# Masked cross-attention: the mask moved from the context to the key product and the value copies, the value bias as one bf16 matmul

## The edit

The context is no longer multiplied by the mask: the key and the value are projected from it as loaded. VectorE's key operation, which read `mask * bias + product`, now reads `(product + bias) * mask`. ScalarE copies the value bank in two halves, each scaled by a column of the mask (the mask transposed once by TensorE at the start). The two fp32 bias matmuls of a batch become one bf16 matmul over the whole bank with a stationary operand of ones; its moving operand holds the bias as three bf16 terms in three rows, split on GpSimd in the prologue and put in place by three more transfers. The tile `exprT` moves into space that another tile has left.

```diff
         out_b = sb("out_b", [P, L])
-        bv0 = sb("bv0", [P, C])
+        bv3 = sb("bv3", [P, C], BF16)
+        ones16 = sb("ones16", [P, P], BF16)
+        mask_cols = sb("mask_cols", [P, KL, B])
+        bv_nat = sb("bv_nat", [16, C // 16])
+        bv_parts = sb("bv_parts", [16, 3, C // 16], BF16)
         bqk = sb("bqk", [P, 2])
...
         x_b = [sb(f"x_b{k}", [P, L]) for k in range(2)]
-        ctx_m = [sb(f"ctx_m{k}", [P, L])[:] for k in range(2)]
+        ctx_b = [sb(f"ctx_b{k}", [P, L])[:] for k in range(2)]
         mask_b = [sb(f"mask_b{k}", [P, L]) for k in range(NC)]
...
         QS = ring(3, "w_raw", [P, GRP, L], BF16)
-        ctx_m += ring(NC - 2, "w_raw", [P, L])
+        ctx_b += ring(NC - 2, "w_raw", [P, L])
 
...
         nm_rows = inside("w_int2", [P, L], BF16)[0:6 * GRP, :]
+        exprT = inside("w_int2", [P, P])
 
...
         best_e = sb("best_e", [P, TOPK])
-        exprT = sb("exprT", [P, P])
 
...
                     pe.transpose(banks[0][:, n * P:(n + 1) * P], small_raw[:, n, :], ident[:])
+                pe.wait_ge(s("mask_rows_in"), 16)
+                for k in range(KL):
+                    pe.transpose(banks[0][:, 3 * P + k * B:3 * P + (k + 1) * B], mask_rows[:, k * P:(k + 1) * P], ident[0:B, 0:B])
                 for n in range(2):
...
                 if b == 0 and half == 0:
-                    pe.wait_ge(s("b6_loaded"), 16 * 2 * NT)
+                    pe.wait_ge(s("b6_loaded"), 16 * (2 * NT + 3))
                     pe.wait_ge(s("w_T_taken"), 4)
...
                     pe.wait_ge(s("w_T_taken"), 7)
-                pe.wait_ge(s("ctx_m_ready"), b + 1)
+                pe.wait_ge(s(f"ctx{b % NC}_loaded"), 32 * (b // NC + 1))
                 pe.wait_ge(s("xn2_ready"), b + 1)
                 take6("qk", b)
-                pe.matmul(X6[:, L:2 * L], wqkvT[:, 1, :], ctx_m[b % NC], start=True, stop=True)
+                pe.matmul(X6[:, L:2 * L], wqkvT[:, 1, :], ctx_b[b % NC], start=True, stop=True)
                 pe.matmul(X6[:, 0:L], wqkvT[:, 0, :], xn2, start=True, stop=True).then_inc(s("qk_bank_ready"), 1)
...
                     pe.wait_ge(s("w_T_taken"), 7)
-                    pe.wait_ge(s("genes_in"), 32)
-                pe.wait_ge(s("ctx_m_ready"), b + 1)
+                    pe.wait_ge(s("genes_in"), 16)
+                pe.wait_ge(s(f"ctx{b % NC}_loaded"), 32 * (b // NC + 1))
                 take7("v", b)
+                pe.matmul(X7[:, 0:KL * C], ones16[:], bv3[:].unsqueeze(1).broadcast_to([P, KL, C]), start=True, stop=False)
                 for sh in range(KL):
                     cols = slice(sh * P, (sh + 1) * P)
-                    pe.matmul(X7[:, cols], ctx_m[b % NC][:, cols], wqkvT[:, 2, :], start=True, stop=False)
-                    mm = pe.matmul(X7[:, cols], mask_b[b % NC][:, cols], bv0[:], start=False, stop=True)
+                    mm = pe.matmul(X7[:, cols], ctx_b[b % NC][:, cols], wqkvT[:, 2, :], start=False, stop=(sh == KL - 1))
                 mm.then_inc(s("v_bank_ready"), 1)
...
                 take7("down_up", b)
-                pe.matmul(X7[:], exprT[:], wduT[:], start=True, stop=True).then_inc(s("down_up_filled"), 1)
+                pe.matmul(X7[:], exprT, wduT[:], start=True, stop=True).then_inc(s("down_up_filled"), 1)
 
...
                 sp.dma_start(bias_nat[:, n, :], b.rearrange("(p n) -> p n", p=16)).then_inc(s("bias_in"), 16)
+            sp.dma_start(bv_nat[:], a["bv"].rearrange("(p n) -> p n", p=16)).then_inc(s("bias_in"), 16)
             sp.dma_start(mask_rows[:], a["mask"].rearrange("b o l -> (b o) l")).then_inc(s("mask_rows_in"), 16)
...
                 sp.dma_start(bqk[:, n:n + 1], src.rearrange("(p o) -> p o", o=1)).then_inc(s("small_in"), 16)
-            sp.wait_ge(s("genes_clear"), 1)
-            sp.dma_start(bv0[0:1, :], a["bv"].rearrange("(o n) -> o n", o=1)).then_inc(s("genes_in"), 16)
             sp.dma_start(genes[:], a["genes"].rearrange("(k p) c -> p k c", p=P)).then_inc(s("genes_in"), 16)
...
                             s("b6_loaded"), 16)
+                for r in range(3):
+                    sp.dma_start(bv3[r:r + 1, :], bv_parts[:, r, :]).then_inc(s("b6_loaded"), 16)
 
...
                     sp.wait_ge(s("x6_free"), turn6["qk", b - NC])
-                sp.dma_start(ctx_m[k], a["ctx"][b]).then_inc(s(f"ctx{k}_loaded"), 16)
+                sp.dma_start(ctx_b[k], a["ctx"][b]).then_inc(s(f"ctx{k}_loaded"), 16)
                 sp.dma_start(mask_b[k][:], bass.AP(a["mask"].tensor, b * L, [[0, P], [1, L]])).then_inc(
...
             pool.drain().then_inc(s("ident_ready"), 1)
-            pool.memset(bv0[:], 0.0)
-            pool.drain().then_inc(s("genes_clear"), 1)
             pool.wait_ge(s("toep_row_in"), 32)
...
                 pool.memset(b6[:], 0.0)
+                pool.memset(bv3[:], 0.0)
+                pool.memset(ones16[:], 1.0)
                 pool.drain()
...
             def split_bias():
-                pool.wait_ge(s("bias_in"), 32)
+                pool.wait_ge(s("bias_in"), 48)
                 pool.wait_ge(s("gammas_ready"), 1)
                 for n in range(2):
                     pool.tensor_scalar(bias_nat[:, n, :], bias_nat[:, n, :], inv_gammas[0:16, n:n + 1], 1.0, ALU.mult, ALU.mult)
                 pool.drain()
                 split3(pool, bias_nat[:], bias_nat[:], [bias_parts[:, n] for n in range(3)])
+                split3(pool, bv_nat[:], bv_nat[:], [bv_parts[:, n] for n in range(3)])
                 pool.drain().then_inc(s("bias_parts_ready"), 1)
...
                 normalise(b, x2[:, b % 6, :], xn2, MEAN2, RSTD2, 1.0, LN_EPS, "xn2_ready")
-
-            def mask_context(b):
-                if not live(b):
-                    return
-                k = b % NC
-                pool.wait_ge(s(f"ctx{k}_loaded"), 32 * (b // NC + 1))
-                pool.tensor_tensor(ctx_m[k], ctx_m[k], mask_b[k][:], ALU.mult).then_inc(s("ctx_m_ready"), 1)
 
...
                 split_qk(m - 5)
-                mask_context(m - 4)
                 add_attention(m - 9)
...
                 normalise_x3(m - 9)
-                mask_context(m - 4)
                 split_maxima(m - 7)
...
                 act.activation(wqkvT[:, 1:3, :].rearrange("p n c -> p (n c)"), banks[0][:, P:3 * P], ACT.Copy)
+                act.activation(mask_cols[:].rearrange("p k b -> p (k b)"), banks[0][:, 3 * P:3 * P + KL * B], ACT.Copy)
                 act.wait_ge(s("clear_act"), 1)
...
                     act.wait_ge(s("o_ready"), 4 * (b - 1))
-                act.activation(v_aug[b % 2][:, :, :, 0:HD], X7[:, 0:L].rearrange("p (k h d) -> p k h d", h=H, d=HD), ACT.Copy
-                               ).then_inc(s("x7_free"), 1)
+                for k in range(KL):
+                    mm = act.activation(v_aug[b % 2][:, k, :, 0:HD], X7[:, k * C:(k + 1) * C].rearrange("p (h d) -> p h d", d=HD),
+                                        ACT.Copy, scale=mask_cols[:, k, b:b + 1])
+                mm.then_inc(s("x7_free"), 1)
 
...
                 act.wait_ge(s("expr_filled"), b + 1)
-                act.activation(exprT[:], X7[:, 0:P], ACT.Copy).then_inc(s("x7_free"), 1)
+                act.activation(exprT, X7[:, 0:P], ACT.Copy).then_inc(s("x7_free"), 1)
 
...
                     dve.wait_ge(s("qk_parts_ready"), b)
-                dve.scalar_tensor_tensor(qk[:, 1, :], mask_b[k][:], bqk[:, 1:2], X6[:, L:2 * L], ALU.mult, ALU.add)
+                dve.scalar_tensor_tensor(qk[:, 1, :], X6[:, L:2 * L], bqk[:, 1:2], mask_b[k][:], ALU.add, ALU.mult)
                 dve.scalar_tensor_tensor(qk[:, 0, :], X6[:, 0:L], bqk[:, 0:1], mask_b[k][:], ALU.add, ALU.mult
```

## The computation

```python
x = x + _L0_xattn_ref(ctx, ctx, _layernorm(x), ssm_kernel, D, 8)      # long convolution per head
x = x + _L0_ffn_ref(_layernorm(x), gate_w, gate_b, val_w, val_b, out_w, out_b)
x = x + _L1_xattn_ref(_layernorm(x), ctx, mask, mask, Wq, bq, Wk, bk, Wv, bv)
x = x + _L1_ffn_ref(_layernorm(x), Wc, temperature, genes, Wd, Wu, norm_w, scale)

def _L1_xattn_ref(target, source, target_mask, source_mask, Wq, bq, Wk, bk, Wv, bv):
    q = jnp.einsum('oc,bct->bot', Wq, target) + bq[None, :, None]
    k = jnp.einsum('oc,bcs->bos', Wk, source) + bk[None, :, None]
    v = jnp.einsum('oc,bcs->bos', Wv, source) + bv[None, :, None]
    ...                                      # 16 heads of 8 channels
    mask = target_mask[:, :, :, None] * source_mask[:, :, None, :]
    dot = mask * dot - (1.0 - mask) * NEG
    amap = softmax(dot, axis=-1) * mask
    out = jnp.einsum('bhts,bhds->bhdt', amap, v)
```

## The kernel as it stood

| | |
|---|---|
| median of three runs | 587.97 us (579.98 to 594.42) |
| span of the profiled execution (its own time) | 582.0 us |
| PE, TensorE matmul | busy 465.4 us, 80% |
| PEld, TensorE weight load | busy 262.6 us, 45% |
| DVE, VectorE | busy 453.5 us, 78% |
| ACT, ScalarE | busy 348.9 us, 60% |
| POOL, GpSimd | busy 386.9 us, 66% |
| mean granted TensorE clock | 0.934 |
| chain that ended last, by engine | PE 26%, issue 19%, POOL 17%, POOLq 12%, DVE 9%, ACT 8%, DMA 5% |

### One profiled run, no edit

How to read it: one execution, slowest core, us unless ns; L and a number is a source line. 1 busy time by engine, 2 the same in 40 slices (tenths; PEclk the granted TensorE clock), 3 DMA queues, 4 the chain that set the end, 5 groups by cost and what they waited for, 6 DMA issues and landing times.

```text
span 582.0 us, 11323 instructions
## 1 busy us (share of the span) xinstructions
PE 465.4 (80%) x3633; PEld 262.6 (45%) x3633; DVE 453.5 (78%) x885; ACT 348.9 (60%) x590; POOL 386.9 (66%) x703
## 2 busy tenths in 40 slices
PE   1786599986977988889889899898988888787442
PEld 1565487765854544444444444444444333332110
DVE  4586489987769978789798898898989887873451
ACT  1469533332121678677788778888876776676331
POOL 6467489998887867677778788786665752342232
PEclk9989899999879999999899999999999988997765
DMA  6970101102560247366463564546645773311100
GB/s 194 359 183 23 47 28 29 28 1 62 82 125 19 80 78 150 95 108 138 92 110 101 97 147 103 100 126 127 130 121 113 138 144 76 54 29 32 48 9 18
DMA packets 93807, 54.48 MB, mean 94 GB/s; under 512 B 16483, under 2 KB 93476, under 8 KB 93750
## 3 DMA queue, kind: packets, MB, share of 16 engines
q1 hardware_dynamic: 93750, 53.78, 41.6%
HBM read 35.84 MB, written 17.42 MB: 92 GB/s over the span
## 4 chain that ended last, share of the span: by engine, by line
PE 26%; issue 19%; POOL 17%; POOLq 12%; DVE 9%; ACT 8%; DMA 5%; SPq 3%; ACTq 1%; DVEq 0%
PE pair L276 6%; PE bank L494 5%; ACT cT L1307 3%; POOL kv L940 3%; POOL w_raw L1017 3%; DVE w_int L1653 3%; POOLq L968 3%; POOLq L966 2%; PE pair L481 2%; POOLq L42 2%; PE bank L386 2%; PE pair L465 2%; DMA w_raw<-w_int 2%; DMA yT<-in_x 2%; POOL w_int L45 2%
## 5 line engine op out<-in xcount | busy, mean ns | idle before, releaser
L1653 DVE TENSOR_REDUCE w_int<-pair 128x4 f32<-128x1024 f32 x128 | 155.2, 1213 | 32.9 <-PE pair L465 31.9
L1307 ACT ACTIVATE cT<-pair 128x1024 f32<-128x1024 f32 x128 | 131.0, 1023 | 39.6 <-PE pair L481 37.2
L276 PE MATMUL pair<-kv,toep 128*128 128x256 f32 x384 | 101.6, 410 | 11.9 <-POOL kv L940 8.4
L276 PEld LDWEIGHTS pair<-kv,toep 128*128 128x128 f32 x384 | 75.2, 205 | 28.4 <-POOL kv L940 8.8
L940 POOL TENSOR_TENSOR kv<-cT 128x512 f32<-128x512 f32 x64 | 66.3, 1041 | 18.5 <-PE pair L276 11.9
L481 PE MATMUL pair<-w_raw,KS 57*128 57x256 bf16 x512 | 51.6, 281 | 33.4 <-ACT cT L1307 24.2
L494 PE MATMUL bank<-cT,v_aug 128*32 128x256 f32 x1024 | 73.2, 406 | 0.2 <-ACT qT L1315 0.2
L1478 DVE TENSOR_TENSOR prod<-pair,qT 128x512 f32<-128x512 f32 x64 | 43.8, 684 | 23.6 <-PE pair L276 22.8
L465 PE MATMUL pair<-KS,w_raw 54*128 54x256 bf16 x512 | 50.8, 277 | 11.4 <-DVE w_int L1653 11.2
L481 PEld LDWEIGHTS pair<-w_raw,KS 57*128 57x128 bf16 x512 | 17.0, 95 | 72.5 <-ACT cT L1307 54.0
L1256 ACT ACTIVATE w_raw<-bank,st 128x512 f32<-128x512 f32 x32 | 22.0, 687 | 40.8 <-PE bank L387 40.7
(11 more groups left out here) (168 smaller groups left out, 950.3 us busy)
## 6 DMA issues: line engine op xcount, KB each, us to landing
w_raw<-scr_q SPq DMA_DIRECT2D x32, 192.0 KB
KS<-scr_k SPq DMA_DIRECT2D x32, 192.0 KB
scr_q<-w_int SPq DMA_DIRECT2D x16, 192.0 KB, 2.4
scr_k<-w_int SPq DMA_DIRECT2D x16, 192.0 KB, 2.6
scr_o<-qT SPq DMA_DIRECT2D x64, 36.0 KB
yT<-in_x SPq DMA_DIRECT2D x4, 512.0 KB, 7.4
ctx_all<-in_ctx SPq DMA_DIRECT2D x4, 512.0 KB, 7.9
x_b<-in_x SPq DMA_DIRECT2D x16, 128.0 KB, 4.7
```

The lines of the kernel that those rows point to most:

```text
L276: mm = pe.matmul(bank[:, lh * n:(lh + 1) * n], toep[:, h, (lh - sh) * P:(lh - sh + 1) * P], rhs[:, sh, :], start=(sh == 0), stop=(sh == lh))
L1307: act.activation(probs[g % 4].rearrange("p j l -> p (j l)"), SC[:], ACT.Exp).then_inc(s("scores_free"), 1)
L1653: dve.tensor_reduce(neg_max[:, :, 2 * g:2 * g + 2].rearrange("p t j -> p j t"), M[:].rearrange("p (j t s) -> p j t s", t=KL, s=L), AX.X, A ...
```

## A guess before measuring

It took GpSimd as nearly full while later convolution units run, then TensorE, VectorE and ScalarE handing work round. -2.8 - 1 - 2 + 1 + 0.5 gave about -4.3 us, 583.7 us; it said 583.5 us, range 574 to 592.

## Timing with the edit

The kernel now needs 0.93% less time.

The changed kernel took 580.49 us (median of 20 runs, 574.51 to 585.07) against 586.76 us (20 runs) for the kernel before: a ratio of 0.9907, with a 95% interval from 0.9884 to 0.993. By the ratio the change gains 5.5 us (the two medians lie 6.3 us apart).

A forecast was written before the change was run, and what follows sets the result against it.

The forecast's parts named there:

- The product in the turns with convolution units: Turns from about 104 to 190 us: GpSimd's context product stands on the chain; 4 x 0.7 = 2.8 us gained, at most 3.5.
- The product in the later turns: Later turns, GpSimd has slack: removing the product mostly lengthens its wait; about 0.1 us a turn remains, 1 us gained.
- The bias matmul: TensorE, end of a turn: one bf16 matmul saves 0.23 us a batch or little more, some 4 us; half counted, 2 us.
- ScalarE's copies: Value copied in two halves: 0.16 us more a batch, bank freed later; 2.6 us for 16, of which 1 us lost counts.
- The prologue: At the start: bias split, two fills, three short transfers and two transposes on otherwise waiting engines; 0.5 us lost.
- The key product on VectorE: VectorE's key operation in each batch: keeps its size, so no term in the sum.

## Afterwards

### Why the prediction was right in its time, and where its terms were off

The prediction, 583.5 us, was a sum of small terms: the product on GpSimd gone, the bias matmul cheaper, ScalarE's copies and the prologue dearer. The direction and the size held (5.5 us gained, 4.3 forecast). The main cause that the runs show is GpSimd's product taken out: that alone made the kernel before 0.66% faster (583.38 us, ratio 0.9934, interval 0.9898 to 0.997), of 0.93% for the whole change. What the bf16 bias matmul adds in the whole time is open. With the product put back in the changed kernel, the rest of the change still left it 0.57% faster than the kernel before (584.84 us, ratio 0.9943, interval 0.9903 to 0.9983). But with the bias alone undone the changed kernel took 579.85 us (ratio 0.9932, interval 0.9903 to 0.9962), no more by the median than the 580.49 us with it, and the intervals overlap.

In the bullets the first, second, fifth, eighth and sixteenth sum are VectorE's additions of x and the convolution for these batches; the stretches between them are read from one profiled execution of each kernel.

- **The product in the turns with convolution units, forecast 2.8 us: right.** GpSimd was full there. Three of the four turns that carried the product (from the fifth to the eighth sum) took 66.2 us before and 65.9 with the product put back, against 63.5 to 64.4 in all five kernels without it: about 2 us, or 0.7 a turn, the length of the product (0.73 us). A second product added 2.1 us more in the same three turns.
- **The product in the later turns, forecast 1 us: right in its mechanism, but not a term of its own.** GpSimd's wait for VectorE's last maxima grew from 0.60 to 1.21 us in the changed kernel, so 0.6 of the 0.73 us went into a wait, as forecast. With the old bias the product was worth nothing there: eight turns (from the eighth to the sixteenth sum) took 184.6 us without it and 184.7 with it. With the new bias they took 183.1 us with it and 181.1 without. One reading is that a cheaper matmul makes the turn short enough for GpSimd to matter; that was not isolated, and the 183.1 comes from the longest execution of its kernel (591.38 us).
- **The bias matmul, forecast 2 us: its saving in a turn was mis-sized most.** It was put at 0.23 us a batch or a little more, and then halved. The value projection went from 1.09 us (start to next product, 441.13 to 442.22) to 0.66, a saving of 0.43: the one bf16 matmul over 256 columns lets the next start after 0.12 us, where the two fp32 ones took 0.23 and, the last, 0.32. In the eight turns nothing was halved: with the product gone they took 181.1 to 182.1 us with the bf16 bias and 184.6 to 184.7 with the fp32 one, 0.3 to 0.45 us a turn. But the whole time does not show this gain. In the profiles the changed kernel leads the one with the fp32 bias by 3.3 us at the sixteenth sum, and both end after 578.7 us: behind that sum the changed kernel needed 224.0 us at a mean granted clock of 0.88, the other 220.6 at 0.90. The error in the size was to take equal columns for equal time across types: 128 fp32 columns take 0.23 us here, 1.8 ns each, and 256 bf16 columns 0.12 us, 0.47 ns each. The Trainium skill, "FP8 and Floating Point Precision", section "TensorE Precision Notes", puts true fp32 at four passes through the array; the ratio of 3.8 in these rows agrees.
- **ScalarE's copies, forecast 0.16 us a batch dearer, of which 1 us in all counts: the cost too small, what of it counts not settled.** The pair takes 0.63 us against 0.38, that is 0.25 more. A scaled half takes 0.37 us, where the 128-column copy that the forecast went by took 0.27 with constants as scale. The Trainium skill, "ScalarE: Activation LUTs", section "What ACT_TABLE_LOAD costs", says that each operand given as one value a partition adds about 93 ns; the 0.10 us here agrees. With a single copy put back the eight turns took 182.1 us, no less than the 181.1 of the changed kernel, and in neither did TensorE wait for a copy there. Behind the sixteenth sum it did: five times in the changed kernel, 1.5 us in all, and once with the single copy, 0.5 us. So 1.0 us of waits goes with the dearer copies, the size that was forecast. Whether it reaches the end of the kernel is not shown: the total with the single copy, 580.03 us with a wide interval (ratio 0.9821 to 0.9947), neither confirms nor excludes it.
- **The prologue, forecast 0.5 us on otherwise waiting engines: wrong.** The changed kernel was 1.4 us behind at the fifth sum, and two engines were not waiting. GpSimd's split of the bias (1.3 us) stands ahead of the last two products for the convolution, and TensorE waited 1.03 us for them in the changed kernel and 1.94 in another execution with the same prologue, where its last twelve convolution matmuls then took 4.49 us at a granted clock of 0.50, the 1.2 GHz level. The first sum started at 63.6 to 67.6 us in the four kernels with this prologue against 62.7 to 63.3 in the three with the old bias. With the split moved into GpSimd's idle time behind the last products, TensorE's wait vanished, but in the profile, of the longest execution (586.07 us), the first sum still came at 64.1 us, and the time, 578.98 us (ratio 0.9867, interval 0.9835 to 0.9899), is 1.5 us below the changed kernel by the medians with overlapping intervals: no gain is shown. The other engine is SyncE. Its three bias transfers (1.85 us) stand right ahead of the load of the next batches of x, and at the second sum VectorE waited 1.14 us for that load; it did so for 0.3 to 1.4 us in all five kernels with the new bias and not at all in the three with the old one. The changed kernel was 0.5 us behind at the first sum and 1.8 at the second, so the larger part of its loss stands there; no run moved these transfers alone. The mean granted clock up to the first sum was 0.97 in the three kernels with the old bias and 0.87 to 0.92 in the five with the new one. In the changed kernel two groups of six convolution matmuls at 49 and 52 us took 2.00 and 2.22 us, where such a group took 1.46 in the kernel before; they lie ahead of the split, and why the clock fell there was not found.
- **The key product on VectorE, forecast unchanged: right.** It took 475 ns, against 470.

The terms missed in opposite ways, too little for the bias in the turns on one side, too little for the prologue and nothing for the end of the kernel on the other, and so it is in part luck that the forecast came out near the measured time. Of the profiled execution, 1.4 us lost before the fifth sum, 2.7 and 3.7 us gained after it, and 1.6 us lost between the sixteenth sum and the end make up the 3.3 us by which it ended earlier. That last stretch went with its granted clock from kernel to kernel, from 217.2 us at 0.91 to 224.0 at 0.87 (the two longest profiled executions took 226.4 at 0.86 and 228.9 at 0.85), in no order by product or bias; what sets the clock there stays open.

### What to carry to other kernels

Price a change by the stage: the same 0.73 us was worth all of its length where GpSimd was full, and nothing, or a part that hung on another change, where it had 0.6 us of slack. Price a matmul by its type as well as its columns, from rows of that type in the same trace. And look for what one-off work of a change stands in front of, on each engine and in the transfer queue: behind three short transfers a load of x came late enough for VectorE to wait 1.14 us, and 1.4 us lost before the fifth batch stand against 6.4 us won in the eleven turns behind it.

### What the hardware showed beyond that

The mean granted clock went with the time from one execution to the next of the same kernel: 574.51 us at 0.940 and 585.07 at 0.920 for the changed kernel, 590.03 at 0.933 and 598.19 at 0.902 with the product twice.

A wait of TensorE may cost more than its own length: at the end of the prologue a wait of 1.94 us was followed by twelve matmuls that took 4.49 us, 1.6 us longer than behind a wait of 1.03 us in the changed kernel. The Trainium skill, "TensorE: Matmul & The Clock Gate", section "HAM oscillation — how this bites in real kernels", describes a kernel whose clock falls behind its waits for data. The rows here agree only in part: a wait of 3.65 us that ended at about 49 us was followed by four transposes and then six convolution matmuls, which took 1.46 us in the kernel before and 2.00 us in the changed one.

The doubled product cost 1.4% against the kernel before (594.59 us in the median); in its profile, of its shortest execution (590.03 us), the eleven turns from the fifth to the sixteenth batch are 5.5 us longer than with one product, and what its other executions lost at clocks from 0.902 to 0.921 was not traced.
